# One GpSimd normalisation per graph, bias rows spread one by one, dummies moved and new orders in a transformer layer on graphs

## The chip, the cores and the metric

The kernel runs on one Trainium2 chip, as the same program on 8 cores; each core has 8 of the 64 graphs and all of the weights. The time is the device time in microseconds of the slowest core, and a run's value is compared as a median.

## The reference

One layer of a graph transformer: 64 graphs of 128 nodes, 256 features, 8 heads of 32, a hidden layer of 1024, all float32.

```python
nx = layernorm(x, ln1_g, ln1_b)
q, k, v = ((nx @ W + b).reshape(B, S, 8, 32) for W, b in ((Wq, bq), (Wk, bk), (Wv, bv)))
scores = einsum('bqhd,bkhd->bhqk', q, k) / sqrt(32)
scores = where(adj_mask[:, None, :, :], scores, -1e9)
out = einsum('bhqk,bkhd->bqhd', softmax(scores), v).reshape(B, S, 256)
x = x + out @ Wo + bo
nx = layernorm(x, ln2_g, ln2_b)
return x + gelu(nx @ W1 + b1, approximate=False) @ W2 + b2
```

## The kernel before, in words

A core's graphs are handled in four pairs, i = 0 to 3; pair i has the graphs 2i and 2i + 1, and its 256 tokens are the columns of most matrix products. There is no loop over the pairs: each engine has a list of calls written out by hand, its queue, and works it off in order. Counting semaphores join the five queues: each call first waits until some counters have reached constants. So a call that waits holds up everything behind it on its engine.

The large products are made of two halves. A float32 tile is split into an upper half (a copy to the reduced type) and a lower half (the tile less its upper half), and three products, upper by upper, lower by upper and upper by lower, are added up in PSUM. Such products have 256 columns. The attention's scores, its weighted values, the transposes and the output projection are plain float32.

What each engine does for a pair or a graph:

- PE (TensorE) transposes the normalised rows (`transposed`), makes keys, queries and values, the scores, the transposes of the softmax weights (`weights_transposed(g, k)`, where k is the half of four heads), the weighted values (`weighted_values`), the output projection, the transposes of the second layer norm (`transposed_2`), and the two products of the MLP (`up(i, c)` for four chunks, `down(i, f)` for eight blocks). Ahead of the first product it runs dummy products on the identity matrix (`warm_up`), and it spreads three bias rows over all partitions by products with a column of ones on one partition (`spread_biases`).
- ScalarE (ACT) copies the spread bias rows, the transposed rows, keys and queries out of PSUM, makes the exponentials head by head (`exps(g, first, last)`, which also sum), copies the first half of the transposed weights (`weights_out`), the heads (`heads_out`) and the second transposes (`n2_out`), and makes the GELU twice, for the upper half and in full (`gelu`).
- VectorE (DVE) makes the layer norms' statistics and norms, upper halves, the masked scores with their minima (`scores_out(g, k)`, four heads a call, overwriting `pw`), reciprocals of the sums, values with their bias, the second half of the transposed weights (`weights_out`), residuals, copies of the first `up` results (`up_out`), the GELU's lower halves (`split_h`), and the outputs.
- GpSimd (POOL) makes inverse deviations, lower halves, masks, additions of biases to `xs`, and multiplies the weights by the reciprocals (`normalise`).
- SP issues all loads but two at the start, and one output transfer a pair (for the last pair one a graph), each behind `y_out`.

The eight PSUM banks set much of the order. Bank 6 alone holds transposed weights (`pt_ps`), so `weights_transposed(g, 1)` waits for ScalarE's copy of the first half (`pt_first`) and `weights_transposed(g + 1, 0)` for VectorE's copy of the second (`pt_second`). Two graphs' weights lie in `pw` at a time: `scores_out(g, k)` of a graph two later waits until the transposes have read the old ones. `transposed_2(1)` writes bank 0 and waits at L1018 until three `up_out` copies are done. The scores of pair 0 wait (L964) until the bias rows have been copied, as both use the banks 2 and 3. `down(i, f)` needs chunk f // 2 of the second weight's lower half. The GELU's full values go to two buffers in turn, and wait for the subtraction that reads them.

## Time and profile before

| what | before |
|---|---|
| median of 3 runs | 106.95 us (106.59 to 108.95) |
| the profiled execution | 106.55 us |
| its span, slowest core (core 5) | 104.8 us |
| spans of the 8 cores | 103.5 to 104.8 us |
| mean granted TensorE clock of core 5 and of core 6 | 0.984 and 1.000 |
| span of core 6 | 104.4 us |
| PE busy | 99.2 us, 95% |
| VectorE busy | 76.3 us, 73% |
| ScalarE busy | 74.7 us, 71% |
| GpSimd busy | 53.4 us, 51% |

The page tells of one execution, on its slowest core. The span runs from the first to the last instruction of that core; launch and end lie around it. Each engine's busy time is the time in which it has an instruction running. Matrix products are pipelined, so a busy PE isn't PE at its peak, and the time from the start of one product to the start of the next is the better measure of its cost. The page also has the chain that ended last, and groups of instructions by line. The other views list waits (who released an engine that had been idle), instructions in order of time, and busy time and granted clock of TensorE in stretches. Times in rows are in microseconds from the span's start.

### The profile page before, as it was taken

The numbers are of one execution on the slowest core, as the hardware profiler recorded it, in microseconds if no ns is written. First come the engines' busy times: TensorE is split into PE (matmuls) and PEld (weight loads), VectorE is DVE, ScalarE is ACT, GpSimd is POOL, SyncE is SP. The second block draws the span as 40 slices with busy tenths as digits, with TensorE's granted clock in tenths as the row PEclk, the third lists the DMA queues.
The fourth block names the chain that finished last, engine by engine and source line by source line (L and its number), as shares of the span: only waits on it lengthen the run. The fifth ranks groups of instructions, "written<-read, shape, count | busy, mean of one in ns | idle before, by whom it ended". The sixth has DMA issues, their size and how long they took to land.

```text
span 104.8 us, 2790 instructions; the slowest of 8 cores (103.5 to 104.8 us)
## 1 busy us (share of the span) xinstructions
PE 99.2 (95%) x942; PEld 93.7 (89%) x942; DVE 76.3 (73%) x287; ACT 74.7 (71%) x243; POOL 53.4 (51%) x66
## 2 busy tenths in 40 slices
PE   4989999799999999999999999999999999999990
PEld 4947989798988999899899997999999999999990
DVE  0378469989999989999899897998455865302551
ACT  3337449999999997994599935919899859307900
POOL 3125369969969999939784969396200000000000
PEclk9995799999999999999999999999999999999999
DMA  2699998000000000000000000000000202000023
GB/s 56 203 236 270 287 321 283 11 3 0 0 6 0 0 6 3 0 0 9 0 3 0 0 0 6 0 6 0 3 0 0 100 22 85 0 0 0 0 87 119
DMA packets 5060, 5.57 MB, mean 53 GB/s; under 512 B 563, under 2 KB 4790, under 8 KB 5046
## 3 DMA queue, kind: packets, MB, share of 16 engines
q1 hardware_dynamic: 4630, 5.00, 15.8%
q10 hardware_dynamic: 416, 0.39, 1.1%
q8 instruction: 8, 0.13, 0.5%
q14 instruction: 6, 0.05, 0.2%
HBM read 4.34 MB, written 1.05 MB: 51 GB/s over the span
## 4 chain that ended last, share of the span: by engine, by line
PE 75%; POOL 10%; ACT 4%; DMA 3%; DVE 2%; issue 2%; POOLq 0%; DVEq 0%
PE bank L1070 22%; PE bank L1051 22%; PE bank L1009 7%; PE bank L986 6%; PE bank L916 4%; POOL pw L315 3%; PE bank L880 3%; DMA xs<-in_x 3%; POOL nt_lo L298 2%; PE bank L972 2%; POOL rstd L290 2%; PE bank L999 2%; PE bank L1023 2%; ACT nt_sb L425 2%; PE bank L922 2%
## 5 line engine op out<-in xcount | busy, mean ns | idle before, releaser
L456 ACT ACTIVATE pw<-pw,min_z 128x128 f32<-128x128 f32 x64 | 24.9, 398 | 2.7 <-DVE min_z L650 2.7
L721 DVE TENSOR_TENSOR h_lo<-h_sb,h_hi 128x256 fp32r<-128x256 f32 x32 | 15.1, 479 | 12.9 <-ACT h_sb L493 12.9
L315 POOL TENSOR_TENSOR pw<-pw,rinv 128x512 f32<-128x512 f32 x16 | 16.7, 1049 | 4.3 <-DVE rinv L658 4.0
L1070 PE MATMUL bank<-mlp_hi,h_hi 128*128 128x256 f32 x64 | 18.4, 288 | 0.2 <-ACT n_sb L475 0.2
L1051 PE MATMUL bank<-n_hi,mlp_hi 128*128 128x256 f32 x64 | 18.6, 291 | 0.0
L1051 PE MATMUL bank<-n_lo,mlp_hi 128*128 128x256 f32 x64 | 18.1, 283 | 0.0
L1070 PE MATMUL bank<-mlp_lo,h_hi 128*128 128x256 f32 x64 | 18.1, 283 | 0.0
L1051 PE MATMUL bank<-n_hi,mlp_lo 128*128 128x256 f32 x64 | 18.1, 283 | 0.0
L1070 PE MATMUL bank<-mlp_hi,h_lo 128*128 128x256 f32 x64 | 18.1, 283 | 0.0
L650 DVE CUSTOM_DVE_ANT_0 pw<-bank,mask_add 128x128 f32<-128x128 f32 x64 | 14.4, 282 | 0.0
L1070 PEld LDWEIGHTS bank<-mlp_hi,h_hi 128*128 128x128 f32 x64 | 12.3, 192 | 0.5 <-DVE h_lo L721 0.4
L456 ACT ACTIVATION_READ_ACCUMULATOR pw<-pw,min_z 128x1 f32 x64 | 12.6, 196 | 0.0
L1051 PEld LDWEIGHTS bank<-n_hi,mlp_hi 128*128 128x128 f32 x64 | 12.3, 192 | 0.1
L1070 PEld LDWEIGHTS bank<-mlp_lo,h_hi 128*128 128x128 f32 x64 | 12.3, 192 | 0.0
L1051 PEld LDWEIGHTS bank<-n_hi,mlp_lo 128*128 128x128 f32 x64 | 12.3, 192 | 0.0
L1070 PEld LDWEIGHTS bank<-mlp_hi,h_lo 128*128 128x128 f32 x64 | 12.3, 192 | 0.0
L1051 PEld LDWEIGHTS bank<-n_lo,mlp_hi 128*128 128x128 f32 x64 | 12.3, 192 | 0.0
L329 POOL TENSOR_TENSOR mlp_lo<-mlp_raw,mlp_hi 128x512 fp32r<-128x512 f32 x8 | 10.7, 1348 | 2.7 <-DVE mlp_hi L680 2.7
L489 ACT ACTIVATE h_hi<-bank,cols 128x256 fp32r<-128x256 f32 x16 | 7.7, 483 | 5.0 <-PE bank L1051 4.9
L986 PE MATMUL bank<-ident,pw 128*128 128x128 f32 x64 | 9.8, 276 | 0.8 <-POOL pw L315 0.6
L916 PE MATMUL bank<-nt_hi,wqkv_hi 128*128 128x256 f32 x32 | 9.5, 318 | 0.0
L493 ACT ACTIVATE h_sb<-bank,cols 128x256 f32<-128x256 f32 x16 | 7.8, 485 | 1.7 <-DVE h_lo L721 1.7
(88 smaller groups left out, 238.4 us busy)
## 6 DMA issues: line engine op xcount, KB each, us to landing
mlp_raw<-in_w SPq DMA_DIRECT2D x2, 1024.0 KB, 10.3
xs<-in_x SPq DMA_DIRECT2D x3, 256.0 KB, 6.6
out<-xs SPq DMA_DIRECT2D x3, 256.0 KB, 2.2
qkv_raw<-in_wk ACTq DMA_DIRECT2D x1, 256.0 KB, 3.7
qkv_raw<-in_wq SPq DMA_DIRECT2D x1, 256.0 KB, 5.2
qkv_raw<-in_wv SPq DMA_DIRECT2D x1, 256.0 KB, 5.3
wo_sb<-in_wo SPq DMA_DIRECT2D x1, 256.0 KB, 7.3
out<-xs SPq DMA_DIRECT2D x2, 128.0 KB, 1.7
```

The costliest lines, as they stand in the source:

```text
L315: nc.gpsimd.tensor_tensor(pw[:, u, hs, :], pw[:, u, hs, :], rinv[:, u, hs].unsqueeze(2).to_broadcast([P, HPT, S]), ALU.mult).then_inc(p_do ...
L329: nc.gpsimd.tensor_tensor(mlp_lo[:, n, part], mlp_raw[:, n, part], mlp_hi[:, n, part].bitcast(FP32), ALU.subtract)\
L456: nc.scalar.activation(pw[:, u, h, :], pw[:, u, h, :], ACT.Exp, bias=min_z[:, u, h:h + 1], scale=-1.0, accum_out=sums[:, u, h:h + 1]).then ...
L489: nc.scalar.activation(h_hi[:, n % HB, :], sums_of, ACT.Gelu, bias=b1_cols[:, f:f + 1]).then_inc(h_hi_done, 1)
L493: nc.scalar.activation(h_sb[:, n % 2, :], sums_of, ACT.Gelu, bias=b1_cols[:, f:f + 1]).then_inc(gelu_done, 1)
L650: nc.vector.tensor_tensor_reduce(out=pw[:, u, h, :], in0=s_ps[j][:, g % 2, k, :], in1=mask_add[:, g, :], scale=-SCALE, scalar=3e38, op0=AL ...
L721: nc.vector.tensor_tensor(h_lo[:, n % HB, :], h_sb[:, n % 2, :], h_hi[:, n % HB, :].bitcast(FP32), ALU.subtract).then_inc(h_lo_done, 1)
L916: nc.tensor.matmul(dst, w[:, n, k, m * P:(m + 1) * P], nt_hi[:, i % 2, k, :], start=(k == 0 and w is wqkv_hi), stop=False)
L986: mm = nc.tensor.transpose(pt_ps[:, h, :], pw[:, g % NB, HPT * k + h, :], ident[:, :])
L1009: mm = nc.tensor.matmul(wo_ps[:, b, :], oT[:, b, k, :], wo_sb[:, k, :], start=(k == 0), stop=(k == KT - 1))
L1051: mm = nc.tensor.matmul(up_ps(i, f), a[:, k, outs], b[:, i % 2, k, :], start=(n == 0), stop=(n == len(terms) - 1))
L1070: mm = nc.tensor.matmul(y_ps(i, j), a[:, n % HB, toks], b[:, f, :], start=(f == 0 and u == 0), stop=(f == FT - 1 and u == 2))
```

## The change

The normalisation of the softmax weights is done by one GpSimd instruction of 1024 elements a partition for a graph, where it was two of 512, and one reciprocal of eight sums where it was two of four. `weights_transposed` therefore waits for the whole graph. The three bias rows are spread by three products of 256 columns with a semaphore each; the third reuses the first one's bank and waits for ScalarE's copy. The dummies come in groups of 10, 4 and 0, where they were 10, 1 and 2, at other places. The four compute engines' lists have a new order.

```diff
-    WARM = (10, 1, 2)
+    WARM = (10, 4, 0)
...
+        def rows_ps(n):
+            return bank[2 + n % 2][:, 0:H]
...
-            def normalise(g, k):
-                pool.wait_ge(rinv_done, 2 * g + k + 1)
-                u, hs = g % NB, slice(HPT * k, HPT * k + HPT)
-                nc.gpsimd.tensor_tensor(pw[:, u, hs, :], pw[:, u, hs, :],
-                                        rinv[:, u, hs].unsqueeze(2).to_broadcast([P, HPT, S]),
+            def normalise(g):
+                pool.wait_ge(rinv_done, g + 1)
+                nc.gpsimd.tensor_tensor(pw[:, g % NB, :, :], pw[:, g % NB, :, :],
+                                        rinv[:, g % NB, :].unsqueeze(2).to_broadcast([P, HEADS, S]),
                                         ALU.mult).then_inc(p_done, 1)
...
             def bias_rows_out(n):
                 act.wait_ge(rows_mm, n + 1)
-                if n == 0:
-                    nc.scalar.activation(bias_rows[:, 0:2, :], halves_of(2), ACT.Copy).then_inc(rows_done, 1)
-                else:
-                    nc.scalar.activation(bias_rows[:, 2, :], bank[3][:, 0:H], ACT.Copy).then_inc(rows_done, 1)
+                nc.scalar.activation(bias_rows[:, n, :], rows_ps(n), ACT.Copy).then_inc(rows_done, 1)
...
-            def reciprocals(g, k):
-                dve.wait_ge(e_done, HEADS * g + HPT * (k + 1))
-                u, hs = g % NB, slice(HPT * k, HPT * k + HPT)
-                nc.vector.reciprocal(rinv[:, u, hs], sums[:, u, hs]).then_inc(rinv_done, 1)
+            def reciprocals(g):
+                dve.wait_ge(e_done, HEADS * (g + 1))
+                nc.vector.reciprocal(rinv[:, g % NB, :], sums[:, g % NB, :]).then_inc(rinv_done, 1)
...
-            def spread_biases():
+            def spread_bias(n):
                 pe.wait_ge(ones_done, 1)
-                pe.wait_ge(bias_in, 48)
-                nc.tensor.matmul(bank[2][:, :], ones_one[:, :], bias_one[:, 0:2, :], start=True, stop=True)\
-                    .then_inc(rows_mm, 1)
-                nc.tensor.matmul(bank[3][:, 0:H], ones_one[:, :], bias_one[:, 2, :], start=True, stop=True)\
+                pe.wait_ge(bias_in[n], 16)
+                if n > 1:
+                    pe.wait_ge(rows_done, n - 1)
+                nc.tensor.matmul(rows_ps(n), ones_one[:, :], bias_one[:, n, :], start=True, stop=True)\
                     .then_inc(rows_mm, 1)
...
             def weights_transposed(g, k):
-                pe.wait_ge(p_done, 2 * g + k + 1)
+                pe.wait_ge(p_done, g + 1)
...
             pe.wait_ge(x_in[0], 16)
+            spread_bias(0)
+            transposed(0)
             warm_up(WARM[1])
-            transposed(0)
-            spread_biases()
+            project_upper(K, k_ps(0, 0), 0, 0)
+            spread_bias(1)
+            spread_bias(2)
+            project_upper(K, k_ps(0, 1), 0, 1)
             warm_up(WARM[2])
-            project_upper(K, k_ps(0, 0), 0, 0)
-            project_upper(K, k_ps(0, 1), 0, 1)
```

The new lists, where the prediction speaks of them (a call's arguments as in the code; what isn't listed keeps its place):

PE from `second_keys` on: queries(1), transposed(2), values(1), scores(1), weights_transposed(0, 0), keys(2), weights_transposed(0, 1), queries(2), weights_transposed(1, 0), weights_transposed(1, 1), transposed(3), values(2), weights_transposed(2, 0), weighted_values(0), scores(2), weights_transposed(2, 1), out_projection(0), keys(3), weights_transposed(3, 0), queries(3), weights_transposed(3, 1), values(3), transposed_2(0), weighted_values(1), scores(3), weights_transposed(4, 0), out_projection(1), weights_transposed(4, 1), up(0, 0), up(0, 1), weights_transposed(5, 0), up(0, 2), weights_transposed(5, 1), transposed_2(1), weighted_values(2), weights_transposed(6, 0), up(0, 3), out_projection(2), weights_transposed(6, 1), up(1, 0), weights_transposed(7, 0), up(1, 1), weights_transposed(7, 1), up(1, 2), weighted_values(3), up(1, 3), transposed_2(2), out_projection(3), down(0, 0), and from there as before.

ScalarE from the start: weights_hi(K), bias_rows_out(0), first_upper, first_transposed_out, weights_hi(Q), keys_out(0, [0]), keys_out(0, [1]), weights_hi(V), bias_rows_out(1), bias_rows_out(2), transposed_out(1), exps of graph 0, keys_out(1), exps(1, 0, 2), queries_out(1), transposed_out(2), exps(1, 2, 8), weights_out(0), exps(2, 0, 7), queries_out(2), exps(2, 7, 8), weights_out(1), keys_out(2), exps(3, 0, 3), transposed_out(3), exps(3, 3, 8), weights_out(2), heads_out(0), exps(4, 0, 8), keys_out(3), weights_out(3), exps(5, 0, 3), queries_out(3), ...

VectorE: first_lower(0), first_lower(1), pair_stats(1), ...; later scores_out(4, 0), reciprocals(3), mlp_upper(2), weights_out(2), scores_out(4, 1), residual(0), ..., norm_2(0), reciprocals(4), mlp_upper(3), weights_out(3), scores_out(5, 1), ..., residual(1), weights_out(4), stats_2(2), stats_2(3), scores_out(6, 1), variances_2(1), up_out(0, 0), up_out(0, 1), scores_out(7, 0), norm_2(1), reciprocals(6), up_out(0, 2), weights_out(5), ..., norm_2(3), mlp_upper(7), split_h(1, 0), split_h(1, 1), outputs(0), split_h(1, 2), ..., split_h(2, 3), outputs(1), ..., split_h(3, 5), outputs(2), split_h(3, 6), split_h(3, 7), outputs(3).

GpSimd from the first normalisation on: normalise(0), lower_half(2), inv_std(3), normalise(1), normalise(2), mlp_lower(0), mlp_lower(1), masks(2), lower_half(3), normalise(3), add_out_bias(1), inv_std2(0), normalise(4), mlp_lower(2), masks(3), mlp_lower(3), add_out_bias(2), normalise(5), inv_std2(1), normalise(6), normalise(7), add_out_bias(3), inv_std2(2), mlp_lower(4), mlp_lower(5), mlp_lower(6), inv_std2(3), mlp_lower(7), add_mlp_bias(0) to add_mlp_bias(3).

## Rows read from the trace of the kernel before

**Rows 1.** The page: the span, and each engine's busy time, share and instructions.

```profile
span 104.8 us, 2790 instructions; the slowest of 8 cores (103.5 to 104.8 us)
...
PE 99.2 (95%) x942; PEld 93.7 (89%) x942; DVE 76.3 (73%) x287; ACT 74.7 (71%) x243; POOL 53.4 (51%) x66
```

**Rows 2.** PE's waits: line, releaser, us in total, times, longest.

```profile
PE bank L986 <- POOL pw L315: 0.6, 1, 0.6
...
PE bank L1070 <- ACT n_sb L475: 0.2, 1, 0.2
```

**Rows 3.** The chain of waits in order of time: start, us, what.

```profile
9.80 1.71 PE bank L916 x8
...
19.11 1.02 POOL pw L315
...
48.38 2.87 PE bank L1051 x24
```

**Rows 4.** A stretch: busy time per engine (instructions), granted clock, DMA share, GB/s.

```profile
9.50:10.00 0.50, 0.50 (x4) 0.50 (x4) 0.41 (x4) 0.38 (x1) 0.40 (x1) 0.50 0.98 264
```

**Rows 5.** PE in order of time: start, us, line, operation, tiles, shape, count.

```profile
6.97 1.12 PE L890 MATMUL bank<-bias_one,ones_one 1*128 1x512 f32 x2
...
33.57 1.89 PE L1009 MATMUL bank<-wo_sb,oT 128*128 128x256 f32 x8
...
45.91 0.60 PE L986 MATMUL bank<-ident,pw 128*128 128x128 f32 x4
```

**Rows 6.** VectorE's split of the second half of the first transposed rows.

```profile
7.16 0.55 DVE L618 TENSOR_SCALAR nt_hi<-bank,cols 128x256 fp32r<-128x256 f32 x1
```

**Rows 7.** Core 6 in order of time: its first key product and first exponential.

```profile
9.38 0.37 PE L916 MATMUL bank<-nt_hi,wqkv_hi 128*128 128x256 f32 x1
...
14.92 0.40 ACT L456 ACTIVATE pw<-pw,min_z 128x128 f32<-128x128 f32 x1 [0.57 <-DVE min_z L650]
```

**Rows 8.** ScalarE in order of time, from its first exponential.

```profile
15.67 0.41 ACT L456 ACTIVATE pw<-pw,min_z 128x128 f32<-128x128 f32 x1 [0.57 <-DVE min_z L650]
...
21.03 0.82 ACT L449 ACTIVATE q_sb<-bank,cols 128x256 f32<-128x256 f32 x2
21.74 0.58 ACT L464 ACTIVATE pT<-bank 128x512 f32<-128x512 f32 x1
22.22 1.01 ACT L425 ACTIVATE nt_sb<-bank,cols 128x256 f32<-128x256 f32 x2
23.12 0.41 ACT L456 ACTIVATE pw<-pw,min_z 128x128 f32<-128x128 f32 x1
...
24.27 0.41 ACT L456 ACTIVATE pw<-pw,min_z 128x128 f32<-128x128 f32 x1
```

**Rows 9.** VectorE in order of time, from 46.8 to 52.7 us.

```profile
46.85 0.75 DVE L684 BATCH_NORM_STATS2 stats<-xs 128x6 f32<-128x256 f32 x2
...
49.19 0.28 DVE L650 CUSTOM_DVE_ANT_0 pw<-bank,mask_add 128x128 f32<-128x128 f32 x1
...
50.03 0.69 DVE L713 COPY mlp_raw<-bank 128x512 f32<-128x512 f32 x1
...
51.29 0.69 DVE L713 COPY mlp_raw<-bank 128x512 f32<-128x512 f32 x1 [0.49 <-PE bank L1051]
51.90 0.73 DVE L697 TENSOR_SCALAR nx<-xs,mv,rstd 128x256 f32<-128x256 f32 x2
52.54 0.17 DVE L658 RECIPROCAL rinv<-sums 128x4 f32<-128x4 f32 x1
52.63 0.40 DVE L680 CAST mlp_hi<-mlp_raw 128x512 fp32r<-128x512 f32 x1
```

**Rows 10.** GpSimd by line and form: busy us, mean ns of one, idle before.

```profile
L315 POOL TENSOR_TENSOR pw<-pw,rinv 128x512 f32<-128x512 f32 x16 | 16.7, 1049 | 4.3 <-DVE rinv L658 4.0
```

**Rows 11.** VectorE's norm and GpSimd's normalisation, each beside the other engine's work.

```profile
19.42 1.33 DVE L605 TENSOR_SCALAR nx<-xs,mv,rstd 128x256 f32<-128x256 f32 x2
...
52.79 1.13 POOL L315 TENSOR_TENSOR pw<-pw,rinv 128x512 f32<-128x512 f32 x1 [0.88 <-DVE rinv L658]
```

More of the change, by code:

```diff
@@ L822, in _ @@
             variances_2(2)
+            mlp_upper(4)
+            split_h(0, 0)
+            up_out(1, 0)
+            split_h(0, 1)
+            up_out(1, 1)
+            weights_out(7)
+            norm_2(2)
+            split_h(0, 2)
             mlp_upper(5)
-            up_out(1, 1)
-            split_h(0, 0)
-            norm_2(2)
+            mlp_upper(6)
             up_out(1, 2)
-            weights_out(7)
             up_out(1, 3)
-            split_h(0, 1)
+            split_h(0, 3)
+            split_h(0, 4)
             split_2(2)
-            split_h(0, 2)
-            mlp_upper(6)
-            mlp_upper(7)
             residual(3)
+            split_h(0, 5)
             stats_2(6)
@@ L838, in _ @@
             variances_2(3)
-            split_h(0, 3)
-            split_h(0, 4)
-            split_h(0, 5)
-            norm_2(3)
             split_h(0, 6)
             split_h(0, 7)
+            norm_2(3)
+            mlp_upper(7)
             split_h(1, 0)
             split_h(1, 1)
+            outputs(0)
             split_h(1, 2)
@@ L869, in _ @@
             split_h(3, 5)
+            outputs(2)
             split_h(3, 6)
             split_h(3, 7)
-            outputs(2)
             outputs(3)
@@ L1097, in _ @@
             queries(1)
-            weights_transposed(0, 0)
             transposed(2)
             values(1)
+            scores(1)
+            weights_transposed(0, 0)
+            keys(2)
             weights_transposed(0, 1)
-            scores(1)
+            queries(2)
             weights_transposed(1, 0)
-            keys(2)
             weights_transposed(1, 1)
-            queries(2)
-            weighted_values(0)
-            weights_transposed(2, 0)
             transposed(3)
             values(2)
+            weights_transposed(2, 0)
+            weighted_values(0)
             scores(2)
@@ L1118, in _ @@
             values(3)
-            weights_transposed(4, 0)
+            transposed_2(0)
             weighted_values(1)
             scores(3)
-            transposed_2(0)
+            weights_transposed(4, 0)
+            out_projection(1)
             weights_transposed(4, 1)
-            out_projection(1)
+            up(0, 0)
+            up(0, 1)
             weights_transposed(5, 0)
-            up(0, 0)
+            up(0, 2)
             weights_transposed(5, 1)
-            up(0, 1)
-            up(0, 2)
+            transposed_2(1)
             weighted_values(2)
             weights_transposed(6, 0)
-            transposed_2(1)
             up(0, 3)
+            out_projection(2)
             weights_transposed(6, 1)
-            out_projection(2)
             up(1, 0)
+            weights_transposed(7, 0)
             up(1, 1)
-            weights_transposed(7, 0)
+            weights_transposed(7, 1)
             up(1, 2)
-            weights_transposed(7, 1)
+            weighted_values(3)
             up(1, 3)
             transposed_2(2)
-            weighted_values(3)
+            out_projection(3)
             down(0, 0)
-            out_projection(3)
             down(0, 1)
```

192 lines of the change are left out of this document (87 added, 105 removed).

## The prediction

> **What bounds the kernel now.** The page comes first: the span is 104.8 us and PE is busy in 99.2 of them [rows 1]. The profiled execution took 106.55 us, so 1.75 us lie around the span; it is 0.40 below the median of the runs shown, 106.95, and level with the lowest, 106.59. The sum below is made against 106.55. Second, PE's waits: apart from the start it waits 0.6 us once, for the first normalised weights, and 0.2 us once, for the third pair's second layer norm before `down(0, 0)` [rows 2]. So hardly more than a microsecond of waiting can be taken from PE behind its first product. Third, the chain of waits: behind 30 us it is nearly all PE, one product of 256 columns each 0.12 us (2.87 for 24); ahead of that it also passes through GpSimd, its piece there being a normalisation [rows 3]. The third row of that group is the other place where time can be had: the first key products took 0.21 us each (1.71 for 8). The stretch table shows why: the granted clock stood at 0.50 there, that is 1.2 GHz [rows 4]. Ahead of its fall PE had waited for the first normalised rows and then run the one-partition products that spread the biases.
>
> **The start.** Before, those products stand between the first transposes and the keys. The two records for 512 columns took 1.12 with their overlapping ends [rows 5], so 256 columns cost at most 0.56; I take 0.5. After, the first of three is ahead of the transposes, where PE waits anyhow: no cost. The eight records of four dummies fill the time until the key inputs are split, which is 7.71 (7.16 + 0.55) [rows 6]; at half clock they reach beyond it, so the keys start between 7.7 and 8.7. I take 7.95, as the key products should then see the full clock. Core 6, whose mean granted clock is 1.000 in the table, needed 5.54 us from its first key product (9.38) to its first exponential (14.92) [rows 7]. In the change two spreads lie within the keys (+1.0), and VectorE's second low half comes ahead of the next pair's statistics, which takes out about 0.3 of waiting. The first exponential comes at 7.95 + 5.54 + 1.0 - 0.3 = 14.2; the third copy of a bias row is on ScalarE ahead of pair 1's transposed rows, and with it I take 14.3 (between 13.9 and 15.1) against 15.67 now [rows 8]: 1.37 earlier.
>
> **What becomes of it.** From there to `out_projection(0)` I walk ScalarE's new order, because PE now stands behind it at three places (the first-half transposes of a graph leave their bank through ScalarE). Until `heads_out(0)` ends it holds 32 exponentials at 0.383 (1.15 for three), 12.3; four pairs of key or query copies at 0.71, 2.8; two pairs of transposed rows at 0.90, 1.8; three `weights_out` and one `heads_out` at 0.48, 1.9 [rows 8]. That is 18.8 us, without a gap, since VectorE's minima stay ahead: 14.3 + 18.8 = 33.1, and 0.1 for the hand-over. PE started that projection at 33.57 [rows 5], with the same work behind it in both orders. **Of the 1.37 us some 0.3 are left**; the rest goes into PE's waits: `weights_out(1)` now follows the graph 2 exponentials, so it ends at 14.3 + 9.2 (24 exponentials) + 2.1 + 0.9 + 1.0 = 27.5, and PE, which from 12.7 on has 72 products at 0.12, two blocks of scores and four of transposes to do, stands ready for `weights_transposed(1, 1)` at about 26.0. A second such wait (0.3) is at `weights_transposed(2, 1)`. The wait for the first normalised weights goes, as `scores(1)` comes first; what is late next is ScalarE.
>
> **A new wait behind it.** From 33.25 PE runs densely. Before, 12.34 us of products lay between `out_projection(0)` and `weights_transposed(5, 0)` (45.91) [rows 5]; after, the same work ends at 45.6. Then follow `up(0, 0)`, `up(0, 1)`, a transpose, `up(0, 2)` and a transpose: 36 products at 0.12 and 2 x 0.44 make 5.2, so PE asks for `transposed_2(1)` at 50.8. That waits for `up_out(0, 2)`, which VectorE reaches late. From the end of `weights_transposed(4, 1)` (45.75 with the hand-over) it does a copy 0.61, two statistics 0.75, four minima 0.84 (49.19 to 50.03), two aggregations 0.2, two copies 1.22, four minima 0.84, the norm 0.64, a reciprocal 0.09 [rows 9]: 5.2, thus 50.95; with the copy itself (0.69) PE goes on at 51.65. **Wait: 0.8** (at least 0.3, if VectorE is there when `up(0, 2)` ends). Before, two other PE steps lay between. The weights copy behind it makes `weighted_values(2)` wait 0.1 more.
>
> **What is costed at nothing.** Sixteen normalisations of 1.05 become eight [rows 10], for which I take 2.0 each (between 1.05, if size cost nothing, and 2.10). GpSimd's time falls a little, and a graph's weights come later; PE's orders put enough ahead of each: by the walk normalisation 1 ends 0.2 ahead of its use, 6 ends 0.3 ahead, the others 0.7 or more; without that cover each costs its lateness. Eight reciprocals fewer give VectorE 8 x 0.09, inside its idle time. The dummy fewer is ahead of a wait. `mlp_upper(7)` and `mlp_lower(7)` move late (behind the last norm and GpSimd's last inverse deviation), but the walk, carried on at the same rates, ends them at about 73.4, and `down(0, 6)` comes at 75.1; the late MLP bias additions end ahead of the outputs. `outputs(0)` now holds VectorE until `down(0, 7)` ends, with ScalarE's GELUs queued behind its subtractions; `up(2, 2)` and `up(2, 3)` (2.9) cover that. `outputs(1)` and `outputs(2)` come ahead or behind some subtractions; four `down` steps (2.9) lie ahead of the first reader of those delayed last, and uncovered it would cost 0.7. The output transfer of pair 2 leaves SP sooner, the last one does not. No other transfer is moved; the bias row waits are split by semaphore alone.
>
> The **sum**: -0.3 + 0.8 + 0.1 - 0.2 (the wait ahead of `down(0, 0)`, which now comes after `out_projection(3)`) = +0.4, so 106.95 against 106.55. With part of the 0.4 between profile and median I say **107.0**, its own range 106.3 to 107.7.
>
> **A rule that speaks against longer instructions.** A VectorE norm took 1.33 us for two while GpSimd normalised from 19.1 [rows 3, 11], and 0.73 elsewhere [rows 9]; a normalisation of 2.0 us could hold VectorE that long. But where a copy stood right behind a reciprocal (52.54), it began at 52.63, ahead of the GpSimd instruction that the same reciprocal released (52.79), and that one took 1.13 [rows 9, 11]. The new order has such a copy, `mlp_upper`, behind the reciprocals of graphs 3 and 4, and mostly work from PSUM in the other six. The Trainium skill, "SBUF — State Buffer", section "Who interferes with whom", says that whichever of the two engines issues first holds their common port pair for the whole instruction and the other blocks entirely. The rows agree with it in both orders; by that rule the sum stands if the copy goes first and becomes the third rival if it doesn't.
>
> **Rivals.** *The start keeps its gain.* VectorE reaches `up_out(0, 2)` in time (wait 0.3) and the first exponential comes at 13.9, the early end: 106.55 - 0.7 + 0.3 - 0.2 = 105.95. For it: 14.3 rests on one other core. Against: nine VectorE steps would each have to be shorter. Chance 0.17. *The change doesn't do what it says at the start*: the clock falls all the same, as dummies are few and two one-row products remain; the first exponential is at 15.1 and all shifts by 0.8: 107.75. Against: those products now lie between full ones. Chance 0.15. *The blocked copy*: both `mlp_upper` copies lose to a 2.0 us normalisation. The first then starts at 35.7, where normalisation 3 ends, rather than at 33.75; behind it come the second minima of graph 4, their exponentials, `keys_out(3)` and ScalarE's half of `weights_out(3)`, which ends at 39.7, while PE is ready for `weights_transposed(3, 1)` at 38.6: 1.1. The second, 1.9 late in the same way, moves VectorE's half of `weights_out(3)` to 43.8, while `weighted_values(1)`, by then 1.1 later, is ready at 42.1: 1.7. So 106.95 + 2.8 = 109.75, **slower by over 2%**. It decides where GpSimd starts less than 0.1 us behind the reciprocal; [rows 9, 11] show 0.25. Chance 0.08. Some 0.05 is for other mishaps.
>
> **The numbers.** The forecast has 0.55. The range takes in its own, the first two rivals and their ends: 105.5 to 108.4. About 2% is what a measurement of this kernel can tell from no change, 2.1 us. Faster than that would need more than all of PE's waits and the slow keys together: 0.04. Slower by that needs the blocked copy: 0.08 and a little for mishaps, 0.10. Within: 0.86.
>
> **What would show it.** The first exponential near 14.3; ScalarE without idle time to 33; a PE wait of over a microsecond for ScalarE's copy at line 986 near 26 to 28; `out_projection(0)` near 33.3; a PE wait of 0.3 to 0.8 at line 1023 near 51 behind VectorE's copy; eight normalisations of about 2 us; full clock from 8 us on. Wrong would be a start that isn't earlier, `mlp_upper` casts of over a microsecond, or PE waiting for GpSimd at line 986.

## The result and the profile after

The changed kernel takes 109.72 us (median of 4 runs, 109.58 to 109.77); the kernel before, run beside it, 106.89. The ratio is 1.0279 (95% interval 1.0256 to 1.0302): **slower by 2.8%**, where 107.0 (105.5 to 108.4) and no change were forecast. Ratios here and below leave out runs counted as slow (over 1.5% above the fastest run of the same kernel, or with one half of the chip longer at a lower clock); in e2 that drops most runs, because of the very cores that are in question, and in e4 all but one, so their runs are given instead.

The page of after: span, busy times and the normalisation, to be held against [rows 1, 10].

```profile
span 107.9 us, 2785 instructions; the slowest of 8 cores (105.3 to 107.9 us)
...
PE 101.3 (94%) x946; PEld 95.1 (88%) x946; DVE 73.1 (68%) x279; ACT 75.5 (70%) x244; POOL 53.1 (49%) x58
...
L317 POOL TENSOR_TENSOR pw<-pw,rinv 128x1024 f32<-128x1024 f32 x8 | 15.3, 1916 | 9.6 <-DVE rinv L649 9.6
```

Eight normalisations of 1.92 us stand for sixteen of 1.05: GpSimd gained 1.4 us, and nobody was waiting for it. The table of cores (span, mean granted clock) says more:

```profile
core 0: 107.9 us, clock 1.000
core 1: 105.6 us, clock 1.000
core 2: 107.1 us, clock 1.000
core 3: 105.5 us, clock 1.000
core 4: 105.3 us, clock 1.000
...
core 6: 107.7 us, clock 1.000
```

Cores 0 and 6 lie at 107.9 and 107.7, cores 1, 3, 4 and 7 at 105.3 to 105.6, and cores 2 (107.1) and 5 (106.3) between. Before, all eight lay between 103.5 and 104.8. So the better cores became about 1.3 us longer, and two lost 2 us more; the time is that of the slowest. Where those 2 us lie is seen in PE's order of time, first on core 0, then on core 1 (start, us, line, operation, tiles, shape, count, idle before):

```profile
1.51 4.64 PE L868 MATMUL bank<-ident 128*128 128x128 f32 x20 [1.51 <-POOL eps L286]
6.08 1.22 PE L875 MATMUL bank<-bias_one,ones_one 1*128 1x256 f32 x2
7.23 1.12 PE L889 MATMUL bank<-ident,nx 128*128 128x128 f32 x4
8.14 1.91 PE L868 MATMUL bank<-ident 128*128 128x128 f32 x8
9.71 0.56 PE L899 MATMUL bank<-nt_hi,wqkv_hi 128*128 128x256 f32 x1
10.06 0.41 PE L899 MATMUL bank<-nt_hi,wqkv_lo 128*128 128x256 f32 x1
10.28 0.41 PE L899 MATMUL bank<-nt_hi,wqkv_hi 128*128 128x256 f32 x1
```

```profile
1.51 4.24 PE L868 MATMUL bank<-ident 128*128 128x128 f32 x20 [1.51 <-POOL eps L286]
5.68 0.69 PE L875 MATMUL bank<-bias_one,ones_one 1*128 1x256 f32 x2
6.44 0.76 PE L889 MATMUL bank<-ident,nx 128*128 128x128 f32 x4
7.04 1.06 PE L868 MATMUL bank<-ident 128*128 128x128 f32 x8
7.91 0.35 PE L899 MATMUL bank<-nt_hi,wqkv_hi 128*128 128x256 f32 x1
8.10 0.28 PE L899 MATMUL bank<-nt_hi,wqkv_lo 128*128 128x256 f32 x1
8.22 0.28 PE L899 MATMUL bank<-nt_hi,wqkv_hi 128*128 128x256 f32 x1
```

On core 0 the one-row product took 1.22 instead of 0.69, the eight records of the four dummies 1.91 instead of 1.06, and the key products start 0.21 apart, as in [rows 3], where the granted clock stood at 0.50 [rows 4]; on core 1 they start 0.12 apart. By its products, then, core 0 was at 1.2 GHz until about 10.8, core 1 at 2.4 GHz from the end of its first dummies. The normalised rows were there at 6.36 (VectorE's norms began at 5.62 and took 0.74), but the transposes stood behind the one-row product until 7.23. ScalarE's first exponentials, core 0 and core 1:

```profile
16.60 0.40 ACT L447 ACTIVATE pw<-pw,min_z 128x128 f32<-128x128 f32 x1 [0.57 <-DVE min_z L642]
```

```profile
14.40 0.40 ACT L447 ACTIVATE pw<-pw,min_z 128x128 f32<-128x128 f32 x1 [0.57 <-DVE min_z L642]
```

From there on the cores agree. PE's three waits behind the first exponential are the same on all eight within 0.1 (the first view: line, releaser, total, times, longest, core 0); their places stand in the second, in order of time:

```profile
PE bank L969 <- ACT pT L455: 1.2, 1, 1.2
PE bank L1006 <- DVE mlp_raw L704: 0.7, 1, 0.7
PE bank L969 <- DVE pT L655: 0.4, 1, 0.4
```

```profile
28.29 0.63 PE L969 MATMUL bank<-ident,pw 128*128 128x128 f32 x4 [0.38 <-DVE pT L655]
30.12 0.63 PE L969 MATMUL bank<-ident,pw 128*128 128x128 f32 x4 [1.20 <-ACT pT L455]
...
35.79 1.97 PE L992 MATMUL bank<-wo_sb,oT 128*128 128x256 f32 x8
...
54.25 0.63 PE L1006 MATMUL bank<-ident,nx 128*128 128x128 f32 x4 [0.66 <-DVE mlp_raw L704]
```

The two profiled executions differ by 109.77 - 106.55 = 3.22. Cut at the first exponential and at `out_projection(0)`, with [rows 5, 8]:

| stretch | before | after | forecast | measured |
|---|---|---|---|---|
| to the first exponential | 15.67 | 16.60 | -1.37 | +0.93 |
| from there to `out_projection(0)` | 17.90 | 19.19 | +1.05 | +1.29 |
| from there to the end of the span | 71.23 | 72.11 | +0.7 | +0.88 |
| around the span | 1.75 | 1.87 | 0 | +0.12 |

Two of the three stretches came out within 0.25 of their forecast. For the third that is partly luck: PE's waits in it grew by 0.66 - 0.2 = 0.46 only, and core 5 is among the shortest of before there (the eight took 71.16 to 71.64, those of after 71.97 to 72.11). The first missed by 2.3 us.

### The profile page after: what moved, and what is told of

Read it like the earlier page. It is cut to its first block, busy times and chain, and to the rows that moved or that the text cites. A ratio compares the mean times of both kernels' runs of the same rounds, so it can differ in the third digit from the quotient of the medians.

```text
span 107.9 us, 2785 instructions; the slowest of 8 cores (105.3 to 107.9 us)
## 1 busy us (share of the span) xinstructions
PE 101.3 (94%) x946; PEld 95.1 (88%) x946; DVE 73.1 (68%) x279; ACT 75.5 (70%) x244; POOL 53.1 (49%) x58
## 3 DMA queue, kind: packets, MB, share of 16 engines
q1 hardware_dynamic: 4630, 5.00, 15.1%
HBM read 4.34 MB, written 1.05 MB: 50 GB/s over the span
## 4 chain that ended last, share of the span: by engine, by line
PE 85%; ACT 8%; DVE 3%; issue 1%; POOL 1%; POOLq 0%; DVEq 0%
PE bank L1053 21%; PE bank L1034 20%; PE bank L992 6%; PE bank L868 6%; PE bank L899 6%; PE bank L969 6%; ACT pw L447 5%; PE bank L863 4%; PE bank L982 4%; PE bank L955 3%; PE bank L905 3%; PE bank L889 2%; PE bank L875 2%; PE bank L1006 2%; ACT q_sb L440 1%; ACT pT L455 1%
## 5 line engine op out<-in xcount | busy, mean ns | idle before, releaser
L712 DVE TENSOR_TENSOR h_lo<-h_sb,h_hi 128x256 fp32r<-128x256 f32 x32 | 14.7, 477 | 10.4 <-ACT h_sb L484 9.8
L317 POOL TENSOR_TENSOR pw<-pw,rinv 128x1024 f32<-128x1024 f32 x8 | 15.3, 1916 | 9.6 <-DVE rinv L649 9.6
L331 POOL TENSOR_TENSOR mlp_lo<-mlp_raw,mlp_hi 128x512 fp32r<-128x512 f32 x8 | 11.3, 1425 | 2.8 <-DVE mlp_hi L671 2.7
L969 PE MATMUL bank<-ident,pw 128*128 128x128 f32 x64 | 9.9, 277 | 1.6 <-ACT pT L455 1.2
L969 PEld LDWEIGHTS bank<-ident,pw 128*128 128x128 f32 x64 | 7.1, 141 | 2.9 <-issue 1.8
```

The lines of the kernel that those rows point to most:

```text
L317: nc.gpsimd.tensor_tensor(pw[:, g % NB, :, :], pw[:, g % NB, :, :], rinv[:, g % NB, :].unsqueeze(2).to_broadcast([P, HEADS, S]), ALU.mult) ...
L331: nc.gpsimd.tensor_tensor(mlp_lo[:, n, part], mlp_raw[:, n, part], mlp_hi[:, n, part].bitcast(FP32), ALU.subtract)\
L712: nc.vector.tensor_tensor(h_lo[:, n % HB, :], h_sb[:, n % 2, :], h_hi[:, n % HB, :].bitcast(FP32), ALU.subtract).then_inc(h_lo_done, 1)
L969: mm = nc.tensor.transpose(pt_ps[:, h, :], pw[:, g % NB, HPT * k + h, :], ident[:, :])
```

## Experiments

Below, the second dummies are the four behind the first transposes (eight records), and a late core is one on which they took 1.9 us instead of 1.06.

**e1: the change with the start of before.** Dummies, bias rows and the lists up to pair 0's scores are those of before; all else is changed.

```diff
-    WARM = (10, 4, 0)
+    WARM = (10, 1, 2)
...
-            spread_bias(0)
-            transposed(0)
             warm_up(WARM[1])
+            transposed(0)
+            spread_biases()
+            warm_up(WARM[2])
...
```

> The changed kernel with the start of the kernel before (two spreading products behind the first transposes, dummies 10, 1, 2, the lists up to the first exponential), the rest as changed. Theory A (the start: on cores whose clock is still at half, the one-row product ahead of the transposes and the four dummies behind them make the first exponential come at 16.6 instead of 14.9; the slowest core sets the time): no core above 107, the slowest span near 106.6, time 108.3 to 108.7, and the typical core 0.4 longer than in the change (105.9 instead of 105.5) because its first exponential is back at 14.9. Theory B (the orders behind the first exponential cost it all, the start nothing): 109.7 or a little more. If the start were the whole of it: 106.9.

Measured: 108.86 (4 runs, 108.17 to 109.26), ratio 1.0158 (1.0101 to 1.0216). First exponentials at 14.5 to 15.9, spans 105.7 to 107.1; the three PE waits stay (1.2, 0.7, 0.4). That is just above the first theory's 108.3 to 108.7. So the old start undoes some 0.9 us of the loss, and 1.6% belong to the rest.

Its longer cores, 0, 1, 3 and 6 (first exponentials 15.61 to 15.91), are long in the way of [rows 3, 4]: the mean granted clock is 0.984 on them, and their keys start 0.21 apart while the column reads 0.50. Cores 2 and 5 of before (15.64 and 15.67) are the same. Core 5 of before, PE:

```profile
1.51 4.31 PE L885 MATMUL bank<-ident 128*128 128x128 f32 x22 [1.51 <-POOL eps L283]
6.28 0.76 PE L906 MATMUL bank<-ident,nx 128*128 128x128 f32 x4 [0.47 <-DVE nx L605]
...
8.58 1.22 PE L885 MATMUL bank<-ident 128*128 128x128 f32 x4
```

On these cores the first dummies became quick before their end, so the clock had risen; it fell during the one-row products or just behind them (here they ran from 6.97 to 8.58, and the column reads 1.00 from 7.0 to 8.0, 0.78 from 8.0 to 8.5 and 0.50 behind). No core of after shows that: its mean granted clocks are 0.997 to 1.000.

**e2: before with the start of the change**, the reverse edit.

> The kernel before with the start of the change alone (rows spread one by one, dummies 10, 4, 0, the lists up to the first exponential); normalisations and orders behind it as before. Theory A: cores with a late clock have their first exponential at 16.5 and 17.9 us on (as before) the output projection at 34.4 instead of 33.6, so the slowest span is near 105.7 to 106.1 and the time 107.4 to 107.9. Theory B: the first exponential is 0.5 to 1.3 earlier everywhere and the time 105.9 to 106.4.

Measured: median 107.57 (10 runs, 105.84 to 107.93), against 107.27 of before beside it. The first theory's 107.4 to 107.9 holds. The spans fall into two groups, 103.0 to 104.9 and 105.2 to 105.9. In eight of ten runs one core or more is in the upper group (107.32 to 107.93), in two none is (105.84 and 106.75). In the profiled run the cores 3, 6 and 7 ran the second dummies in 1.91 and had the first exponential at 16.5 to 16.64; the other five, with 1.06, at 14.2 to 14.8. The start alone thus makes late cores and early cores, in the old orders too.

**e3: the change, with the first bias row's product moved** from ahead of the transposes to behind the first key products, to the other two.

```diff
-            spread_bias(0)
             transposed(0)
             warm_up(WARM[1])
             project_upper(K, k_ps(0, 0), 0, 0)
+            spread_bias(0)
             spread_bias(1)
             spread_bias(2)
...
```

> The changed kernel with the first row's product, and its copy on ScalarE, moved behind the first key products to the other two rows' (all three side by side in banks 2 and 3), so that PE goes from the 20 dummy records to the transposes. Theory A with the one-row product as its cause: the clock has risen by the transposes or soon behind them on every core, the first exponential comes by 15.0 on all, spans 105.3 to 106.0, time 107.3 to 107.9. Rival: the cause is the dummies themselves (too few ahead, four at half clock behind), then some cores still have 16 or later and the time stays above 109.

Measured: 108.32 (4 runs, 108.21 to 108.52), ratio 1.0117 (1.0072 to 1.0161). No late core in the profiled run, and all spans of the four runs between 105.7 and 106.6. Core 0 here, PE in order of time:

```profile
1.51 4.64 PE L868 MATMUL bank<-ident 128*128 128x128 f32 x20 [1.51 <-POOL eps L286]
6.06 0.94 PE L887 MATMUL bank<-ident,nx 128*128 128x128 f32 x4
6.84 1.06 PE L868 MATMUL bank<-ident 128*128 128x128 f32 x8
```

Its first dummies were as slow as on core 0 of after (4.64), but the products behind them are quick. The time is 0.4 above what was expected, and the first exponentials are at 14.5 to 15.2, not 14.1 to 14.9: from the first key product to the first exponential the cores take 7.06 to 7.19 us, where the good ones of after took 6.50. Of that, 0.43 is the third one-row product among the keys (six records in 1.56, four in 1.13); PE's scores also wait 0.2 for ScalarE's copies of the rows.

**e4: before with the whole normalisation alone**, in the old orders; each call stands where the second half stood, `normalise` and `reciprocals` are those of the change.

```diff
-            normalise(1, 0)
             lower_half(2)
-            normalise(1, 1)
+            normalise(1)
...
-            reciprocals(1, 0)
...
-            reciprocals(1, 1)
+            reciprocals(1)
```

> The kernel before with nothing but the normalisation (and its reciprocal) made whole, at the place of each second half, in the old orders. If a whole normalisation costs nothing by itself: 106.9. If its lateness counts: the first transposes of weights, at 20.2 before, wait for the second reciprocal (21.2) and 1.9 us of GpSimd and come at 23.2, 3 us later, with transposes of pair 2, values and the rest queued behind; some of it is waited away later, time 108.5 to 110.

Measured: 130.6 (6 runs, 127.61 to 132.9): 23 us above the 107.27 of before beside it (20 in its fastest run), and 20 above what was expected. PE's and GpSimd's waits, and the page's row of the granted clock:

```profile
PE bank L968 <- POOL pw L314: 15.1, 7, 3.5
```

```profile
POOL pw L314 <- DVE rinv L648: 19.9, 6, 5.1
```

```profile
PEclk9985999596897799999959959999999999999999
```

In the old lists GpSimd's whole normalisation waits for VectorE's reciprocal of the eighth exponential, and what it had ahead of it before, half a graph's weights, is gone; PE waits 15.1 us in seven waits, and in the slices of those waits the granted clock falls as well. A lateness reckoned call by call misses this: every late step delays the lists that wait for it in turn. One such step is VectorE's norm of pair 2, which stands beside the whole normalisation here (core 0, VectorE, then GpSimd):

```profile
19.53 2.34 DVE L596 TENSOR_SCALAR nx<-xs,mv,rstd 128x256 f32<-128x256 f32 x2
```

```profile
19.83 1.90 POOL L314 TENSOR_TENSOR pw<-pw,rinv 128x1024 f32<-128x1024 f32 x1
```

It took 2.33 to 2.35 on all eight cores, 1.33 in before [rows 11], and 0.74 in after, whose order keeps the two apart.

**e5: e3 with full dummies in the place of the early one-row product** (`warm_up(2)` ahead of `transposed(0)`).

```diff
             pe.wait_ge(x_in[0], 16)
+            warm_up(2)
             transposed(0)
```

> The kernel of the run before it with the late first row (spread0_late), and two more dummies (four records) at the place where the change has the one-row product, so that PE is as long busy there but with full products. Theory A1 (the one-row product itself keeps the clock down, being light work): the records behind the transposes run at 0.13 us on every core, no first exponential above 15.3, time 108.2 to 108.6, as without it. Theory A2 (any delay of the transposes does it): some cores still show 1.9 us for the eight dummy records and a first exponential above 16, time 109 or more.

Measured: 108.61 (4 runs, 108.52 to 108.97), ratio 1.0170 (1.0141 to 1.0199). The second dummies took 1.06 on every core, first exponentials 14.7 to 15.5, and none of the 32 spans of its runs is over 107.1. Work in that place made no late core when it was full products; the one-row product did.

**e6: the change with half normalisations again**, in the new orders.

```diff
...
-            normalise(1)
+            normalise(1, 0)
+            normalise(1, 1)
...
```

> The changed kernel with each normalisation and reciprocal split into its halves again, at the same place of the new lists, and the transposes of weights waiting for their half. Forecast's theory (in these orders every normalisation ends ahead of its use): the same time as the change, 109.4 to 110.0, GpSimd 1.4 us busier. Rival (the whole normalisation makes PE wait somewhere on the way): 1 us less or more, 108.7 or below.

Measured: 109.86 (4 runs, 109.74 to 112.81), ratio 1.0277 (1.0254 to 1.0300), the change's own, with the same three waits (1.1, 0.7, 0.4) and late cores (core 7: dummies 1.92, first exponential 16.79). In the new orders one long instruction or two short ones make no difference that these runs can tell.

**e7: e3 with three swaps meant to take the three waits away.**

```diff
 ScalarE:
+            weights_out(1)
             queries_out(2)
             exps(2, 7, 8)
-            weights_out(1)
...
 VectorE:
+            weights_out(0)
             scores_out(2, 1)
-            weights_out(0)
...
-            scores_out(7, 0)
             norm_2(1)
             reciprocals(6)
             up_out(0, 2)
+            scores_out(7, 0)
```

> spread0_late with three neighbours exchanged in the lists: ScalarE's weights_out(1) ahead of queries_out(2) and the last exponential of graph 2; VectorE's weights_out(0) ahead of scores_out(2, 1); VectorE's scores_out(7, 0) behind norm_2(1) and up_out(0, 2). Theory C (the waits of 1.2, 0.4 and 0.65 us at the weights' transposes and the second transposes are the loss of the orders): 0.5 + 0.4 + 0.4 less, spans near 104.8 and time 106.9 to 107.3 where spread0_late has 108.3. Rival (the engines behind are full, so the waits move to other places): 108.0 to 108.5.

Measured: 110.25 (4 runs, 110.07 to 111.23), ratio 1.0336 (1.0258 to 1.0414), about 2 us above e3 (1.9; the expectation of e11 puts it at 1.2) instead of below it. The waits moved: 0.9 for ScalarE's `pT`, 0.9 at `weighted_values` for VectorE's, 0.5 at L863 for ScalarE's `k_sb`, 0.4 at `transposed_2(1)`.

**e8: before with a start of full products.** Its own halves and orders; ten dummies, transposes, four dummies, the first half of the keys, and only then three one-row products, into three banks.

```diff
-    WARM = (10, 1, 2)
+    WARM = (10, 4, 0)
...
+            transposed(0)
             warm_up(WARM[1])
-            transposed(0)
-            spread_biases()
+            project_upper(K, k_ps(0, 0), 0, 0)
+            spread_bias(0)
+            spread_bias(1)
+            spread_bias(2)
+            project_upper(K, k_ps(0, 1), 0, 1)
             warm_up(WARM[2])
-            project_upper(K, k_ps(0, 0), 0, 0)
-            project_upper(K, k_ps(0, 1), 0, 1)
...
```

> The kernel before with a start of its own: 20 dummy records, the transposes, eight dummy records, the first key products, the three bias rows side by side (banks 2, 3 and 5), copied on ScalarE ahead of the first keys; halves and orders behind it as before. Theory A1: the clock is up on all cores by the transposes or soon behind, the first exponential comes at 14.0 to 14.8 everywhere instead of 14.0 to 15.7, all spans 103.2 to 104.3, time 105.6 to 106.2, faster than before by 0.5 to 1.2 us. Rival: some cores still start late, 106.9 or more.

Measured: 106.52 (10 runs), ratio 0.9999 (0.9946 to 1.0051). Six runs at 106.1 to 106.6, three at 107.5 to 107.6 with one core at 105.7 or 105.8, and one at 111.18. The median lies between the first theory's range and its rival's. In the profiled run the first exponentials are at 14.55 to 15.50. The latest is core 5, where the first rows of `x` came 0.8 us later than on core 0 (VectorE's first statistics at 4.52 and 3.71) and PE waited 1.08 us for the first norms. What made the long core of the other runs isn't seen, as they have no profile.

**e9: e8 with GpSimd's lower half of V's weights behind pair 1's norms**; **e10: e9 with eleven dummies for ten** (the last two lines).

```diff
+            pool.wait_ge(nx_done, 4)
             weights_lo(V, slice(0, 2))
...
-    WARM = (10, 4, 0)
+    WARM = (11, 4, 0)
```

> The kernel before with its own halves and orders and the start of e8 (dummies behind the first transposes, the three one-row products behind the first key products), and one wait more: GpSimd's lower half of V's weights begins only when pair 1's two norms are done. What each theory expects: (A) in e8 the two costs of a start were the one-row product ahead of the transposes, which is gone there, and on single cores the second norm of pair 1 held up by GpSimd's long subtraction; with both gone the first exponential is between 14.3 and 15.2 on every core, no core shows a second norm of over a microsecond, the spans lie between 103.2 and 104.4, and the time is 105.6 to 106.3 against 106.9. (B) the blocked norm did not set the slowest core's end: spans as in e8, 103.6 to 104.6, with one core at 105.8 in some runs, time 106.1 to 106.6.

> As e9, with eleven dummies ahead of the first transposes instead of ten, 0.4 more of full products. (A) the transposes wait for the norms on every core anyhow (0.6 in e8 on core 3), so a longer row of dummies costs nothing and leaves less of a pause: the same time as e9 within 0.3, and no core with slow dummies behind the transposes. (B) the dummies reach beyond the norms: the first exponential 0.2 to 0.4 later than in e9, time +0.2 to +0.4.

Measured: e9 106.34 (12 runs), ratio 0.9948 (0.9920 to 0.9976); e10 106.40 (12 runs, eleven of them between 105.98 and 106.72), ratio 0.9949 (0.9921 to 0.9977). The expectation of e9 speaks of e8's cores as held up by pair 1's second norm; that was a misreading of core 5's wait, which is that for `x`. The long norm belongs to after (core 2, below) and e6, and in e8's profile every norm of pair 1 took 0.74. In both profiled runs here no norm of pair 1 took over 0.74 either and no core was late; first exponentials 14.57 to 15.16 and 14.56 to 15.33. PE's waits of e9 behind the start are the old ones, 0.6 and 0.2 [rows 2].

These two are half a per cent below before, with an interval clear of 1. e9's 106.34 is just above the first theory's range and inside the second's, so the two theories of e9 aren't told apart. Whether the added wait does anything isn't shown: e9 has two of twelve runs with one core at 106.1 or 106.2, e10 one, e8 four of ten with one at 105.7 or 105.8. In the time e9 and e10 can't be told apart either. e9 and e3 have nearly the same start and differ in the orders (whole or half normalisations made no difference in e6): on cores with the first exponential at 15.16 and 15.17 the spans are 104.2 and 106.3. **The new orders cost 2.1 us**; the forecast's terms for those two stretches come to 1.75.

**e11: e3 with the last swap of e7 alone.**

> e3 (the changed kernel, first bias row's product behind the first key products) with one swap alone: VectorE copies up_out(0, 2) ahead of scores_out(7, 0). The three swaps of e7 together made it 1.2 us slower. (A) the swap of ScalarE's weights_out(1) and of VectorE's weights_out(0) did that harm, by delaying exponentials, and this one takes away the wait of 0.66 at transposed_2(1) without a new one over 0.3: 107.7 to 108.1 against e3's 108.3. (B) this swap is as bad as the wait that it removes, as graph 7's first minima and its exponentials come later: 108.2 to 108.8, with a wait at weights_transposed(7, 0) or (6, 1).

Measured: 109.41 (4 runs, 109.13 to 110.72), ratio 1.0267 (1.0197 to 1.0337), 1.1 above e3. The wait at `transposed_2(1)` fell only from 0.65 to 0.44, and a wait of 0.93 arose at `weighted_values(2)` (core 2, VectorE, then PE):

```profile
51.54 0.69 DVE L704 COPY mlp_raw<-bank 128x512 f32<-128x512 f32 x1 [0.48 <-PE bank L1032]
52.15 0.28 DVE L642 CUSTOM_DVE_ANT_0 pw<-bank,mask_add 128x128 f32<-128x128 f32 x1
...
52.99 0.69 DVE L655 COPY pT<-bank 128x512 f32<-128x512 f32 x1
```

```profile
52.38 0.63 PE L1004 MATMUL bank<-ident,nx 128*128 128x128 f32 x4 [0.44 <-DVE mlp_raw L704]
53.93 1.08 PE L980 MATMUL bank<-pT,v_sb 128*32 128x128 f32 x32 [0.93 <-DVE pT L655]
```

VectorE is at the copy early now and idles 0.48 until PE has made its input; the minima that it could have done then stand behind it, ahead of the next copy that PE needs. The wait moved one call on and grew: worse than either expectation, and in a place that neither named. This swap alone carries 1.1 of e7's 1.9 us.

Core 0 of that profiled run (span 108.9) was late without any one-row product ahead of its transposes:

```profile
1.51 4.63 PE L868 MATMUL bank<-ident 128*128 128x128 f32 x20 [1.51 <-POOL eps L286]
6.88 1.09 PE L887 MATMUL bank<-ident,nx 128*128 128x128 f32 x4 [0.73 <-DVE nx L597]
7.76 1.91 PE L868 MATMUL bank<-ident 128*128 128x128 f32 x8
```

PE had been idle for 0.73 us in that place. So it isn't only the one-row product; but a pause need not do it either, as core 5 of e8, idle for 1.08 behind dummies of 4.63, had its second dummies in 1.06.

**e12: the change with thirteen first dummies for ten**, its one-row product in its place.

```diff
-    WARM = (10, 4, 0)
+    WARM = (13, 4, 0)
```

> The changed kernel with thirteen dummies ahead of the first bias row's product instead of ten (26 records instead of 20). In the runs so far a core whose second dummies took 1.91 had always run its first 20 records in 4.63 to 4.64, 0.23 each, that is all at half clock; cores whose records became quicker before the end (3.9 to 4.5) never did. (A) the clock rises some 4 to 5 us after the first dummy on each core, and the one-row product harms only where it comes ahead of that: with 26 records no core has second dummies of 1.9, the latest first exponential comes at 15.0 to 15.4 (dummies to about 7.0, one-row product 0.7, transposes 0.6, second dummies 1.1, copies ahead of the keys hidden), and the time is 108.2 to 108.9 against 109.7 of the change. (B) the one-row product lowers a clock that had risen: cores with second dummies of 1.9 remain in most runs, the latest first exponential at 16.8 to 17.2, time 109.7 to 110.4.

Measured: 109.04 (5 runs, 108.84 to 109.07), ratio 1.0216 (1.0191 to 1.0241). Second dummies 1.06 on every core, spans 105.7 to 107.2 in all five runs. Core 7:

```profile
1.51 5.81 PE L868 MATMUL bank<-ident 128*128 128x128 f32 x26 [1.51 <-POOL eps L286]
7.25 0.69 PE L875 MATMUL bank<-bias_one,ones_one 1*128 1x256 f32 x2
7.87 0.66 PE L889 MATMUL bank<-ident,nx 128*128 128x128 f32 x4
8.37 1.06 PE L868 MATMUL bank<-ident 128*128 128x128 f32 x8
```

The one-row product behind more dummies takes 0.69 and leaves the clock up: this one, of 256 columns and without a pause ahead of it, doesn't lower a clock that has risen (in before and e1 the clock fell at a longer run of them, on six of the sixteen cores profiled). The first theory holds, at a price just above its range, since the dummies themselves now reach to 7.25 on cores whose clock rises late (latest first exponential 15.77 for the 15.4 expected).

## Why the prediction was wrong

**The failed step is the start: the first exponential at 14.3 us (13.9 to 15.1).** On five of eight cores it was right (14.10 to 14.90); but the time is that of the latest core, and there it was 16.60. What the prediction named as the first sign of being wrong, a start that isn't earlier, is what came (before: 15.67). In its own terms two steps failed: that the first one-row product, ahead of the transposes, costs nothing since PE waits there anyhow, and that the keys, from 7.95 on, see the full clock. On core 0 the norms were done at 6.36 and the transposes began at 7.23; the keys began at 9.71, 1.76 late, and from there to the exponential it took 6.89 for the forecast's 6.35. On cores 1, 3, 4, 5 and 7 the keys began at 7.60 to 8.39 and the rest took 6.49 to 6.51. Two things were missing.

First, **the core.** The start was worked out for one core, core 6, and set against the slowest core of before. Even the five good ones of after spread over 0.8 us, and the latest is at 14.90: 0.6 of the 2.3 us. The forecast should have been that of the latest of eight.

Second, **the clock**, the other 1.7 (16.60 against 14.90). e3 got 1.4 of it back in the time (109.72 to 108.32), although its own start is half a microsecond longer. What the runs show: the ten first dummies end before the clock has risen on some cores (all 20 records at 0.23, 4.63 to 4.64 together). Only such cores ever had second dummies of 1.9, and then the keys too ran at 1.2 GHz. In the profiled runs with the one-row product next (after, e2, e6) this befell 6 of 9 of them; where the transposes come next (e3, e7, e8, e9, e11), with a pause or without, 1 of 21. With full dummies in that place none (e5), and with 26 records ahead the same one-row product made no late core (e12). All runs together, most of them without a profile, point the same way: spans over 1.5 us above their kernel's median, at a mean granted clock of 0.99 or more, are 33 of 144 in after, e2 and e6, 9 of 368 in e3 and e7 to e11, and none of 72 in e5 and e12.

On the three of nine that were spared the one-row product itself took 0.95 to 1.02, between 0.69 and 1.22, so the clock rose while it ran; on the six it took 1.22, and the clock stayed low through the twelve full records behind it. What picks the cores whose clock rises late stays open, and so does why it comes so much later behind a one-row product.

The fall of the clock that the prediction read in [rows 4] is on no core of after. What came in its place is a clock that had not yet risen, which the granted-clock column doesn't show (last section). The distances in the trace of before held the warning: on its cores 0, 3, 6 and 7, core 6 being the one that the start was worked out from, all 22 first records ran at 0.23 (5.06 together).

The **second rival** came nearest: the clock is low at the start all the same. But it spoke of a fall and blamed the two one-row products within the keys, priced it at 0.8 where it cost 2.3, and got 0.15. With the forecast's other terms, 106.95 + 2.3 = 109.25 is half a microsecond short of the result.

The other steps, one by one:

- Orders to `out_projection(0)`: forecast 18.95 from the first exponential, measured 19.2 on late and good cores alike. The waits: 1.2 for ScalarE at `weights_transposed(1, 1)` (forecast 1.5); 0.4 for VectorE at `weights_transposed(1, 0)`, which was not forecast, and none at `weights_transposed(2, 1)`, where 0.3 was; so the nearness of the sum is in part luck. The gain was to vanish there, and on the earliest core it did: core 4 has its first exponential at 14.10 and `out_projection(0)` at 33.30, 0.27 ahead of before.
- `transposed_2(1)`: 0.66 for 0.8, at L1006 behind VectorE's copy, as forecast. The 0.2 ahead of `down(0, 0)` went, as forecast; the 0.1 at `weighted_values(2)` isn't among PE's waits.
- Normalisation 1.92 for 2.0, costed at nothing: confirmed by e6, and PE never waits for GpSimd at L969. But the reason given, that the orders put enough ahead of each, is the whole matter: in the old orders it costs 20 us or more (e4).
- The blocked copy, the third rival: it didn't happen. The `mlp_upper` casts took 0.37 to 0.42 on core 0, and the two 1.97 us normalisations beside them began 0.16 later than they. That its 109.75 stands next to the measured 109.72 is chance.
- The first rival (105.95, the start keeps its gain) needed all eight cores early and shorter VectorE steps; neither came.
- "Full clock from 8 us on" was named as the sign of a right start. By the spacing of its products core 0 had it at about 10.8.

One thing that the sum had nowhere: on core 2 of after the first exponential came at 15.89 although its dummies were quick (1.06). VectorE's norm of pair 1, then GpSimd, core 2:

```profile
11.98 1.69 DVE L597 TENSOR_SCALAR nx<-xs,mv,rstd 128x256 f32<-128x256 f32 x2 [1.36 <-POOL rstd L293]
```

```profile
12.24 1.27 POOL L306 TENSOR_TENSOR wqkv_lo<-qkv_raw,wqkv_hi 128x512 fp32r<-128x512 f32 x1 [0.30 <-ACT wqkv_hi L409]
```

On core 1 the norm ran from 11.41 to 12.15 and GpSimd began at 12.12: 0.74. On core 2 GpSimd began between VectorE's two instructions, and the pair took 1.69, to 0.2 after GpSimd's end. It is seen once more, on core 4 of e6 (1.74, first exponential 15.92). No wait orders the two engines there in after; the wait of e9 would. The rule weighed in the prediction bears on this pair: the Trainium skill, "SBUF — State Buffer", section "Who interferes with whom", says that a VectorE instruction in a two-port mode contends with GpSimd (it lists `tensor_scalar`, the operation of this norm, among those that can be in one): whichever issues first holds the shared port pair for the whole instruction, and the other blocks. The trace agrees, 1.69 against 0.74. The prediction looked for it at the `mlp_upper` copies; the runs show it at the norms, here and, with the 1.90 us normalisation, in e4 (2.34).

## What to carry to other kernels

The time of eight cores is the latest of eight starts: read the start on every core and forecast the slowest, above all where a clock or a race makes two groups of cores. A warm-up is long enough when the products behind it are quick on the slowest core; in these runs late cores were rare where full products stood between it and the first real work, and frequent where a one-row product did. And a hand-written order is a schedule made for certain lengths: take an edit and its new order apart before giving either the credit or the blame (here the merged instruction made no difference in the new order and cost 20 us or more in the old one).

## What the runs showed of the hardware

The mean granted clock of core 0 of after is 1.000, and the stretch from 8.5 to 9.5 reads 1.00 as well (busy time per engine, granted clock, DMA share, GB/s):

```profile
8.50:9.50 1.00, 1.00 (x7) 1.00 (x6) 0.97 (x3) 0.76 (x3) 0.00 (x0) 1.00 1.01 291
```

Yet the dummies in it took 1.91 instead of 1.06. At the start of these executions the distance from one product's start to the next told the clock, and the column didn't; later it did, as in [rows 3, 4], where 0.50 goes with 0.21. The Trainium skill, "TensorE: Matmul & The Clock Gate", section "Wait — 56ns, not 53.3ns?", gives that distance as the columns divided by 1.2 GHz while the array is cold. For 256 columns the estimate by it is 0.213 us, and the rows have 0.21. Its section "Seeing it yourself" warns that recorded clock events on trn2 have been unreliable; this column agrees with that.

GpSimd's normalisation cost 9% less per element in the longer instruction: 1.92 us for 1024 a partition, 1.05 for 512 [rows 10].
